# A vision tower on eight cores: where the projection rests and the lookup steps stand in the stream's slots

## What was changed

`rest` of the slot's "k" and "q" jobs stands at the head of VectorE's slot, ahead of the output sum, the post steps and the mask, where it stood behind the mask. Lookup tiles of a group start 8 slots apart where they started 6 apart (the groups stay 24 apart), and the twelve steps of a tile are spread over slots 1 to 18 behind its start where they took 1 to 14. The similarity jobs of a tile move with its start. The exponential of a tile moves from its seventh to its eighth slot, and the slot loops run to 156 where they ran to 154.

```diff
 def tile_slot(lt):
-    return look_slot(lt // 3) + 6 * (lt % 3)
+    return look_slot(lt // 3) + 8 * (lt % 3)
...
-LOOK_AT = (1, 2, 2, 4, 5, 5, 7, 9, 9, 10, 12, 14)
+LOOK_AT = (1, 2, 3, 4, 5, 6, 8, 9, 10, 11, 13, 18)
...
-    return [lt for lt in range(LOOKS_IN) if slot == tile_slot(lt) + 7]
+    return [lt for lt in range(LOOKS_IN) if slot == tile_slot(lt) + 8]
...
-    for s in range(STREAM + 10):          # in lookahead_jobs, ScalarE, VectorE and TensorE
+    for s in range(STREAM + 12):
...
# VectorE
                 for s in range(STREAM + 12):
+                    for i in jobs_at(s, 0):
+                        if is_pair(JOBS[i]):
+                            rest(i)
                     cc = s // 3 - 3
...
                             accum_out=rowmax[:, s % UNITS:s % UNITS + 1]).then_inc(masked, 1)
-                    for i in jobs_at(s, 0):
-                        if is_pair(JOBS[i]):
-                            rest(i)
                     for g, k in post_steps(s, 1):
                         post_step(g, k)
```

More of the change, by code:

```diff
@@ L833, in stream @@
                     high_part(i)
-                for s in range(STREAM + 10):
+                for s in range(STREAM + 12):
                     if s < STREAM:
```

## The computation

```python
h = tokens(x)                                  # (8, 1025, 128) with the class token
h = h + L0_attn(layernorm(h))                  # 8 heads, K=64; scores == 0 are masked; output layernorm
h = h + L0_ffn(layernorm(h))                   # product-key lookup, below
h = h + L1_attn(layernorm(h))                  # one head; the masked row comes from image 0
h = h + L1_ffn(layernorm(h))                   # routed grouped-query attention

def L0_ffn(x):
    q = (x @ W_q) ...                          # 2 sides, 8 heads, 64 wide
    sim = einsum('pbnhd,hkpd->pbnhk', q, keys) # 64 keys a side and head
    sx, ix = top_k(sim[0], 16); sy, iy = top_k(sim[1], 16)
    scores, pk_idx = top_k(all sums sx + sy, 16)
    h = gelu(x . down_embed[pk_idx]); h = softmax(scores) * h
    return h . up_embed[pk_idx]
```

## Baseline

| what | before |
|---|---|
| median of three runs | 1204.48 us |
| the profiled execution, its own time | 1205.79 us |
| its span, slowest core (core 2) | 1204.0 us |
| PE busy | 975.6 us (81%) |
| DVE busy | 856.7 us (71%) |
| ACT busy | 676.4 us (56%) |
| chain that ended last | DVE 45%, PE 41%, issue 6%, ACT 5% |

### Its profile

One profiled execution on the slowest core, in us unless ns is written; L12 is line 12 of the kernel. 1 busy time (PEld: TensorE's weight loads), 2 busy tenths in 40 slices (PEclk: granted clock), 3 DMA queues, 4 the chain that ended last, 5 costly groups with the idle time before them and its releaser, 6 DMA issues.

```text
span 1204.0 us, 17095 instructions; the slowest of 8 cores (1197.4 to 1204.0 us)
## 1 busy us (share of the span) xinstructions
PE 975.6 (81%) x5316; PEld 722.8 (60%) x5316; DVE 856.7 (71%) x3606; ACT 676.4 (56%) x993; POOL 144.9 (12%) x259
## 2 busy tenths in 40 slices
PE   2679999999889899899888988846666428898996
PEld 2467787877667677677666766733344415555554
DVE  1335556678897689978898889663997568878751
ACT  1257788788665777778667866713222213254443
POOL 0000000001211012211221122100333040000000
PEclk9779999999898999999999989976777758799887
DMA  4322211111112221111111111000000100000000
GB/s 108 72 68 59 47 25 24 25 44 27 24 36 60 47 59 36 25 24 24 24 24 25 24 24 25 1 1 0 1 1 0 22 6 1 1 1 1 1 7 12
DMA packets 40696, 31.22 MB, mean 26 GB/s; under 512 B 16579, under 2 KB 40222, under 8 KB 40606
## 3 DMA queue, kind: packets, MB, share of 16 engines
q1 hardware_dynamic: 39302, 29.02, 10.7%
q10 hardware_dynamic: 1304, 1.11, 0.4%
HBM read 4.36 MB, written 0.52 MB: 4 GB/s over the span
## 4 chain that ended last, share of the span: by engine, by line
DVE 45%; PE 41%; issue 6%; ACT 5%; SPq 2%; DMA 1%; POOL 0%; DVEq 0%; ACTq 0%
PE ps L1495 34%; DVE rings L1151 8%; DVE rings L1148 5%; DVE stage L1220 4%; PE ps L1711 4%; DVE sims L1177 3%; ACT rings L731 3%; DVE best L1218 2%; DVE stage L1425 2%; DVE top L1201 2%; DVE top L1181 2%; DVE top L1173 2%; DVE sims L1198 2%; DVE pair_rest L1123 2%; PE ps L1534 1%
## 5 line engine op out<-in xcount | busy, mean ns | idle before, releaser
L1495 PE MATMUL ps<-pt_whole,v_all 114*128 114x342 f32 x864 | 279.5, 460 | 0.0
L1495 PEld LDWEIGHTS ps<-pt_whole,v_all 114*128 114x128 f32 x864 | 162.9, 195 | 68.3 <-issue 6.5
L1148 DVE TENSOR_SCALAR rings<-rings 114x1025 f32<-114x1025 f32 x144 | 101.2, 703 | 143.8 <-ACT rings L731 120.3
L731 ACT ACTIVATE rings<-ps 114x1026 f32<-114x1026 f32 (+1 forms) x146 | 149.7, 1025 | 65.0 <-PE ps L1495 41.3
L731 ACT ACTIVATE pt_whole<-ps 114x1026 f32<-114x1026 f32 x144 | 147.9, 1027 | 67.9 <-PE ps L1711 65.0
L1151 DVE CUSTOM_DVE_ANT_0 rings<-rings 114x1025 f32<-114x1025 f32 x144 | 179.2, 1245 | 4.9
L846 ACT ACTIVATE rings<-rings,rowmax 114x1025 f32<-114x1025 f32 x144 | 165.3, 1148 | 22.4 <-DVE rowmax L1151 22.4
L1711 PEld LDWEIGHTS ps<-ident,rings 114*114 114x114 f32 x1296 | 138.6, 136 | 38.0 <-issue 22.8
L1711 PE MATMUL ps<-ident,rings 114*114 114x114 f32 x1296 | 151.6, 263 | 0.0
L944 ACT ACTIVATE big<-ps 114x684 f32<-114x684 f32 (+1 forms) x108 | 75.1, 738 | 99.2 <-PE ps L1495 98.7
L1495 PE MATMUL ps<-k_all,q_high 128*114 128x342 f32 x432 | 117.1, 382 | 5.3 <-DMA q_rest<-pair_rest 5.3
(11 more groups left out here) (255 smaller groups left out, 1389.6 us busy)
## 6 DMA issues: line engine op xcount, KB each, us to landing
q_high<-pair_high SPq DMA_DIRECT2D x96, 85.5 KB, 2.1
q_rest<-pair_rest SPq DMA_DIRECT2D x96, 85.5 KB, 2.2
k_all<-pair_high SPq DMA_DIRECT2D x48, 85.5 KB, 2.1
k_all<-pair_rest SPq DMA_DIRECT2D x48, 85.5 KB, 2.2
base<-in_position_table SPq DMA_DIRECT2D x1, 513.0 KB
w_vo<-in_L_attn_Wv ACTq DMA_DIRECT2D x1, 512.0 KB
w_o<-in_L_attn_Wo ACTq DMA_DIRECT2D x1, 512.0 KB
routes<-in_L_ffn_W_q SPq DMA_DIRECT2D x2, 256.0 KB
```

Of the source, the lines that this page charges most:

```text
L731: return nc.scalar.activation(dst, src, ACT.Copy)
L1148: link(nc.vector.tensor_scalar(mring[:, s % 3, 0:SEQ], ring[:, s % 2, 0:SEQ], 0.0, MASKED * math.sqrt(K0), ALU.is_equal, ALU.mult))
L1495: return nc.tensor.matmul(out_, lhsT, rhs, start=start, stop=stop)
```

## Expected

It bounded the gain by TensorE's idle time from 280 to 780 us, about 49 us at most. Terms 20 + 7 - 6 = 21 us gave 1184 us, range 1164 to 1203 us.

## On the chip

The kernel now needs 4.1% less time.

| what | before | after |
|---|---|---|
| median | 1205.07 us (1203.39 to 1206.14, 4 runs) | 1155.72 us (1153.21 to 1156.15, 4 runs) |
| ratio, 95% interval | | 0.9587 (0.9569 to 0.9606) |
| profiled execution, own time and span | 1205.79, 1204.0 us | 1155.73, 1153.9 us (core 1) |
| PE busy | 975.6 us (81%) | 960.0 us (83%) |
| DVE busy | 856.7 us (71%) | 857.2 us (74%) |

A forecast was written before the change was run, and what follows sets the result against it.

The forecast's parts named there:

- The wait for the rest: In the lookup stretch, TensorE's 30.0 us waiting on bank 7 for `pair_rest`; with `rest` first, 20 us were to go.
- the most that spreading can give: From 280 to 780 us, at 97.6% TensorE busy the stretch would take 451 us: at most about 49 us gained.
- the stretch with the lookups: 280 to 780 us, where the lookup runs beside the stream: TensorE busy 440.22 of 500 us, losing 59.8 us to VectorE's bunching.
- The output sum: In the lookup stretch, TensorE's 14.8 us wait for the output sum, to be halved by even lookup steps: 7 us gained.
- Value and similarity jobs in one slot: At six tile starts that also hold a value job, similarities wait for its copy: about 1 us each, 6 us lost.
- Even steps: Lookup steps placed evenly in the stream were to halve TensorE's 14.8 us wait for the output sum: 7 us.
- The other side: VectorE, `rest` first, idles for ScalarE's high part in slots it limits: near 1215 us; chance 0.11 for slower by over 0.2%.
- six collisions: Tile starts at slots 59, 62, 75, 78, 83 and 86, which also hold a value job: about 1 us lost each.

## Looking back

### Why the prediction was wrong

The forecast was 1184 us (1164 to 1203) and faster; the kernel came to 1155.7 us, 49 us faster where 21 were forecast. The direction and the main mechanism were right. The step that failed is that TensorE's busy time was held fixed: there was no term for its clock, and the same matmuls ran 19.1 us shorter at the higher one. Besides, the start of the stream was left out, and the largest term was too small.

**Main cause of the measured time.** The stream is the first attention of both images, 144 slots from the first to the last exponential. A key or query projection's second read-out (`rest`, on VectorE) frees the one PSUM bank that every side product of the stream goes through. Moved ahead of the mask, it frees it up to 1.94 us earlier (the mask's two instructions) in each slot that has one. With this order alone, and the lookup tiles and steps left where they were, the kernel took 1162.7 us, 42 us less of the 49; TensorE's wait for the rest fell from 45.3 to 7.5 us in the stream. Tiles 8 slots apart with new step places took off another 7 us.

**The wait for the rest, forecast 20 us: too small.** The forecast took this wait from 300 to 750 us, where it was 30.0 us, and let two thirds of it go. It reasoned that 1.94 us of each of 20 waits would go, but these waits were 1.5 us each on average, so by that reasoning all of it had to go. In slots 42 to 143 it fell from 31.5 to 2.5 us. Over the whole stream it fell from 45.3 to 6.0 us; ahead of slot 42 it had been 13.8 us, 10.0 of them in slots 0 to 12, and was 3.5 us after.

**No term for the clock: the step that failed.** The forecast bounded the gain by TensorE's idle time at a fixed busy time ("about 49 us is the most that spreading can give", of a stretch of 500 us). But the gaps also held the clock down. In the stream the granted clock stood at the lower of its two levels (1.2 and 2.4 GHz) for 62.2 us before and 20.4 us after, and the same matmuls took 642.6 us before and 623.5 us after. So 32.6 us of the 51.7 us that the stream lost are idle time, and 19.1 us are shorter matmuls. This splits TensorE's time; it does not measure what the clock by itself would be worth. That gaps are the cause, and not something else in the change, was shown at the start of the stream: with nothing changed but two matmuls added in each of six slots, which ran in TensorE's idle time, the granted clock of slots 0 to 12 went from 0.89 to 1.00 and that stretch from 65.7 to 61.9 us. The kernel took 1201.0 us, some 4.5 us less for more work. The split gives 5.5 us for the clock in that stretch, the run 3.7 us. That the same holds behind slot 42, where most of the lower level was, rests on the two traces and not on a run of its own. The Trainium skill, TensorE: Matmul & The Clock Gate, section "A second HAM failure mode: psum-queue depth-cycling", tells of a like pattern in a bf16 kernel that cycles through the PSUM banks: short idle times between groups of matmuls make the clock swing between half and full. The trace agrees for this fp32 kernel: TensorE was 90% busy in the stream (642.6 of 714.6 us) and still fell to the lower level more than ten times.

**Only the stretch with the lookups was priced.** Slots 0 to 42, ahead of it, gave 17.2 of the 51.7 us (9.2 idle, 7.9 busy), 13.1 of them in slots 0 to 12 with no lookup step near. In slots 42 to 143, roughly the stretch that the forecast did price, TensorE's idle time fell by 23.4 us, close to the 21 forecast, and its busy time by 11.2 us. That the idle time came out so near is partly luck, as the terms were off in both directions.

**The output sum, forecast 7 us: 4.7 us came.** TensorE's waits for it fell from 22.5 to 17.8 us (all rows that name it). It was not the order that did it: with the order alone they stayed at 22.6 us. The forecast did not count that eight of the 24 similarity jobs now stand in a slot with an output job, where none did.

**Value and similarity jobs in one slot, forecast 6 us lost: 8 us lost.** TensorE's waits for ScalarE's copies of values and similarities (`v_all` and `sims`) rose from 3.4 to 11.6 us.

**Even steps: the places counted, and not the 8 slots by themselves.** The forecast treated 8 slots a tile as the gain. With the order and 8 slots, but the old twelve step places, the kernel took 1189.8 us, 27 us more than with 6 slots and the same places (1162.7 us). Stacked every 8 slots, the old places put three steps in each of two successive slots and none in two others. Putting the last step of a tile at slot 18 brought it to 1177.1 us, by ending a wait of VectorE for GpSimd (19.4 us); the new places of the other steps brought the other 21 us.

**The other side did not come.** VectorE does idle for ScalarE's high part with the rest at the head of its line, as the forecast's way to a slower kernel had it. That way's own terms, 0.5 us in each of 48 projections and six collisions doubled, are 24 and 12 us, and do not give its 1215 us, which is 10 us over the kernel before. No loss from this idle time shows, since it stands in place of another: VectorE's waits in the stream, before and then after, were

```profile
DVE rings L1148 <- ACT rings L731: 120.3, 47, 12.4
```

```profile
DVE pair_rest L1123 <- ACT pair_high L731: 62.7, 28, 12.8
DVE rings L1151 <- ACT rings L731: 21.4, 16, 2.6
```

VectorE's busy time in the stream was the same (547.7 and 546.2 us), in 51.7 us less.

### What to carry to other kernels

Within a slot, put first what another engine waits for, and last what has slack: the same instructions in another order were worth 42 us here. When a gain is bounded by idle time, look at the granted clock in the same rows: at the lower level, busy time shrinks too when the gaps go, here by 19 us on top of 33. When work of period P is respaced, stack its steps modulo the new period, and check the turns of every engine it hands over to: at 8 slots a tile, the twelve step places that had served at 6 took 34 us longer than new ones.

### What the runs showed of the hardware

TensorE finished sooner with more to do. Two extra matmuls a slot in six slots, 12 in all, made the kernel some 4.5 us faster (ratio 0.9957, 0.9941 to 0.9973), since the granted clock was then at its upper level from the start of the stream to slot 12 on all eight cores. With 30 extra matmuls, 3.04 us of work a slot, the time was still 0.2% under that of before (0.9981, 0.9966 to 0.9997). On the slowest core of the kernel before, the longest idle time of TensorE between 58 and 100 us was 2.4 us, and the clock fell twice in that stretch, at 78.2 and 85.0 us.

How often the clock falls for the same gaps differs between executions and cores. In the run with the spacing alone, where the order at the start is that of before, the granted clock fell to the lower level six times between 50 and 97 us and slots 0 to 12 took 69.4 us, against 65.7 us in the kernel before. Within the one profiled execution of the kernel before, that stretch took from 63.8 us (core 0) to 67.6 us (core 5). With two matmuls added in the gaps all eight cores took 61.9 or 62.0 us, and with the rest first all took 52.6 us. So with the gaps went the scatter between cores.
